# A two-product graph layer in float32: the order of its first chunks, the form of its first product, and the steps of its last panel

## What was changed

The first product is cut by the columns of adj in place of the parity of the tile: each tile is multiplied twice, each time with 256 of the 512 columns. Its bank is then 256 columns wide, and `flip_v` is two transposes of 128 x 128 in place of four products with a fold matrix. In the making of e the order of the steps is another, each chunk's transposes have a bank of their own, and the product by W is one matmul of 128 columns for two tiles, where there were two of 64. x's chunks are loaded between the first loads of adj, and small inputs go through other queues. The second product of the last panel is made in three steps (tiles 0 to 7 and 16 to 23; 8 to 15 and 24 to 31; 32 to 39), with the centering products between them; it waits until all pairs are turned. For the fifth group gamma is part of a second centering matrix. The diff, cut to its core:

```diff
-        fin_bank = [v_sum[0], v_sum[1], v_flip, spare, h_sum[0]]
+        flip_bank = [h_sum[0], h_sum[1], v_sum[1], v_flip, spare]
+        late = [v_sum[0], v_sum[1], v_flip, spare]
+        fin_bank = [h_sum[0], h_sum[1], late[0], late[1], late[2]]
+        fin_gamma_bank = late[3]
...
-            sp.dma_start(diag[:, 0:TU], diag_u.rearrange("(p t) -> p t", t=TU)).then_inc(diag_in, 16)
-            sp.dma_start(diag[:, TU:T], diag_i.rearrange("(p t) -> p t", t=TI)).then_inc(diag_in, 16)
-            for c in range(2, CHUNKS):
-                load_x(c)
+            for k in range(CHUNKS - 2):
+                load(0, k)
+                load_x(k + 2)
             for p in range(PANELS):
-                for k in range(GROUPS):
+                for k in range(CHUNKS - 2 if p == 0 else 0, GROUPS):
                     if p >= 2:
                         sp.wait_ge(step_done, 2 * (p - 2) + (1 if k < 2 * WIDE // LOAD else 2))
                     load(p, k)
...
             def add_h(c):
-                pool.wait_ge(product_taken, 2 * c + 2)
+                pool.wait_ge(product_taken, c + 1)
                 pool.wait_ge(hv_ready, c + 1)
                 nc.gpsimd.tensor_tensor(e[:, chunk(c), :], e[:, chunk(c), :], hv[:, chunk(c), :],
...
-            act.dma_start(par[:, 0, :], row_of(par_u).to_broadcast([P, 2])).then_inc(w_in, 16)
-            act.dma_start(par[:, 1, :], row_of(par_i).to_broadcast([P, 2])).then_inc(w_in, 16)
+            act.wait_ge(w_cleared, 1)
             for half in range(2):
-                act.dma_start(w_both[D * half:D * half + D, 0, :], W_u).then_inc(w_in, 16)
-                act.dma_start(w_both[D * half:D * half + D, 1, :], W_i).then_inc(w_in, 16)
+                act.dma_start(w_two[D * half:D * half + D, 0, D * half:D * half + D], W_u).then_inc(w_in, 16)
+            act.dma_start(diag[:, 0:TU], diag_u.rearrange("(p t) -> p t", t=TU)).then_inc(diag_in, 16)
+            act.dma_start(diag[:, TU:T], diag_i.rearrange("(p t) -> p t", t=TI)).then_inc(diag_in, 16)
+            for half in range(2):
+                act.dma_start(w_two[D * half:D * half + D, 1, D * half:D * half + D], W_i).then_inc(w_in, 16)
 
             act.wait_ge(eps_ready, 1)
...
             def take_turned(c):
                 act.wait_ge(rows_flipped, c + 1)
-                at_least(act, e_product, 2 * (c - 1))
-                nc.scalar.activation(turned[:, c % 2].rearrange("p k r -> p (k r)"), h_sum[c % 2][:],
+                at_least(act, e_product, c - 1)
+                nc.scalar.activation(turned[:, c % 2].rearrange("p k r -> p (k r)"), flip_bank[c][:],
                                      ACT.Relu).then_inc(turned_ready, 1)
...
                 nc.scalar.activation(hv[:, chunk(c), :], hv[:, chunk(c), :], ACT.Relu).then_inc(clipped, 1)
 
+            square(0)
             for c in range(CHUNKS):
-                square(c)
                 take_turned(c)
+                if c + 1 < CHUNKS:
+                    square(c + 1)
                 root(c)
                 clip(c)
 
             def take_v(p):
                 act.wait_ge(pair_added, PAIRS * (p + 1))
-                nc.scalar.copy(v_t[:], v_sum[p % 2][:]).then_inc(v_taken, 1)
+                nc.scalar.copy(v_t[:], v_sum[p % 2][:, 0:W // 2]).then_inc(v_taken, 1)
...
+            def fin_squares(m):
                 act.wait_ge(fin_centered, m + 1)
                 nc.scalar.activation(fin_square[:, m, :], fin_bank[m][:], ACT.Square).then_inc(fin_squared, 1)
+            def fin_root(m):
                 act.wait_ge(fin_var, m + 1)
                 nc.scalar.activation(fin[:, 1, m, :], fin[:, 0, m, :], ACT.Sqrt, bias=eps[:],
                                      scale=1.0 / D).then_inc(fin_std, 1)
+            for m in (0, 2):
+                fin_squares(m)
+                fin_squares(m + 1)
+                fin_root(m)
+                fin_root(m + 1)
+            fin_squares(TAIL)
+            fin_root(TAIL)
...
-                dve.wait_ge(dve_step, 2 * c + 1)
-                nc.vector.tensor_scalar(mean[:, chunk(c)], total[:, chunk(c)], 1.0 / D, None,
-                                        ALU.mult).then_inc(dve_step, 1)
-                dve.wait_ge(dve_step, 2 * c + 2)
...
             def take_product(c):
                 dve.wait_ge(gain_scaled, c + 1)
-                for odd in range(2):
-                    dve.wait_ge(e_product, 2 * c + odd + 1)
-                    nc.vector.tensor_tensor(e[:, chunk(c), :].rearrange("p (k o) d -> p o k d", o=2)[:, odd],
-                                            h_sum[2 + odd][:, 0:4 * D].rearrange("p (k d) -> p k d", d=D),
-                                            gain[:, chunk(c)].rearrange("p (k o a) -> p o k a", o=2, a=1)[:, odd]
-                                            .to_broadcast([P, 4, D]), ALU.mult).then_inc(product_taken, 1)
+                dve.wait_ge(e_product, c + 1)
+                nc.vector.tensor_tensor(e[:, chunk(c), :], h_sum[2 + c % 2][:].rearrange("p (t d) -> p t d", d=D),
+                                        over_d(gain[:, chunk(c)]), ALU.mult).then_inc(product_taken, 1)
...
             center_rows(0)
             center_rows(1)
             var(0)
-            dve.wait_ge(w_in, 6 * 16)
+            center_rows(2)
+            dve.wait_ge(par_in, 2 * 16)
             dve.wait_ge(diag_in, 2 * 16)
             for kind, part in ((0, slice(0, TU)), (1, slice(TU, T))):
                 last = nc.vector.tensor_scalar(diag[:, part], diag[:, part], par[:, kind, 0:1], par[:, kind, 1:2],
@@ -378,25 +401,24 @@
             last.then_inc(gain_ready, 1)
             dve.wait_ge(gain_ready, 1)
             inverse(0)
-            center_rows(2)
+            take_product(0)
             var(1)
-            take_product(0)
+            center_rows(3)
             inverse(1)
-            center_rows(3)
+            take_product(1)
             var(2)
-            take_product(1)
+            center_rows(4)
             inverse(2)
-            center_rows(4)
+            take_product(2)
             var(3)
+            turn(0, 0, 1)
             inverse(3)
-            take_product(2)
+            take_product(3)
             var(4)
+            turn(0, 1, 3)
             inverse(4)
-            turn(0, 0, 4)
-            take_product(3)
-            turn(0, 4, 8)
             take_product(4)
-            turn(0, 8, PAIRS)
+            turn(0, 3, PAIRS)
 
             dve.wait_ge(xr_ready, CHUNKS)
             for p in range(1, PANELS):
@@ -405,53 +427,68 @@
                 turn(p, WIDE_AT, NARROW_AT)
                 take_h(p - 1, 1)
                 turn(p, NARROW_AT, PAIRS)
-            take_h(PANELS - 1, 0)
-            take_h(PANELS - 1, 1)
-            for m in range(TAIL + 1):
-                squares = fin_square[:, m, :].rearrange("p (a d) -> p a d", d=D)
-                rows = fin_bank[m][:].rearrange("p (a d) -> p a d", d=D)
-                z = fin_z[:, m, :].rearrange("p (a d) -> p a d", d=D)
+            def take_part(banks, part, first, count):
+                dve.wait_ge(step_done, LAST_STEP + part + 1)
+                for g in range(G):
+                    rows = h_acc[:, first:first + count, g, :]
+                    sums = banks[g][:, 0:count * SQ].rearrange("p (t r) -> p t r", r=SQ)
+                    nc.vector.tensor_tensor(rows, sums, rows, ALU.add).then_inc(h_taken, 1)
+            def fin_sum(m):
                 dve.wait_ge(fin_squared, m + 1)
-                nc.vector.tensor_reduce(fin[:, 0, m, :], squares, AX_X, ALU.add).then_inc(fin_var, 1)
...
                 dve.wait_ge(fin_rstd, m + 1)
-                nc.vector.tensor_tensor(z, rows, over_d(fin[:, 2, m, :]), ALU.mult).then_inc(fin_scaled, 1)
-            z = fin_z[:, TAIL, :].rearrange("p (a d) -> p a d", d=D)
+                nc.vector.tensor_tensor(fin_z[:, m, :].rearrange("p (a d) -> p a d", d=D),
+                                        rows[:].rearrange("p (a d) -> p a d", d=D), over_d(fin[:, 2, m, :]),
+                                        ALU.mult).then_inc(fin_scaled, 1)
+            dve.wait_ge(h_taken, LAST_STEP * G)
+            take_part(h_sum, 0, 0, WIDE // 2)
+            fin_sum(0)
+            fin_sum(1)
+            fin_scale(0, fin_bank[0])
+            fin_scale(1, fin_bank[1])
+            take_part(late, 1, WIDE // 2, WIDE // 2)
+            fin_sum(2)
+            fin_sum(3)
+            fin_scale(2, fin_bank[2])
+            take_part(h_sum, 2, WIDE, NARROW)
+            fin_scale(3, fin_bank[3])
+            fin_sum(TAIL)
+            dve.wait_ge(gamma_centered, 1)
+            fin_scale(TAIL, fin_gamma_bank)
             dve.wait_ge(fin_scaled, TAIL + 1)
-            dve.wait_ge(norm_in, 2 * 16)
-            nc.vector.tensor_tensor(z, z, over_tiles(gamma[:], 8), ALU.mult).then_inc(fin_scaled, 1)
-            dve.wait_ge(fin_scaled, TAIL + 2)
...
+                                    fin_z[:, TAIL, :].rearrange("p (a d) -> p a d", d=D),
```

(137 more changed lines are left out.)

37 lines of the change are left out of this document (24 added, 13 removed).

## What the kernel has to compute

```python
def layernorm(x): m, v = mean(x), var(x); return (x - m) / sqrt(v + 1e-5)

h = maximum(layernorm(x), 0)
u = par_u[0] * par_u[1] * (diag_u[:, None] * h[:nu] @ W_u) + h[:nu]
i = par_i[0] * par_i[1] * (diag_i[:, None] * h[nu:] @ W_i) + h[nu:]
e = concatenate([u, i])                 # 5120 x 64
g = adj @ (adj.T @ e)                   # the two products
out = x + layernorm(g) * ln_gamma + ln_beta + h
```

## Where the time went without the edit

| what | value |
|---|---|
| time, median of 3 runs | 416.85 us (416.01 to 418.59) |
| the profiled execution's own time | 416.06 us |
| span of that execution | 414.3 us |
| busy TensorE / DVE / ACT / POOL | 384.1 / 291.3 / 60.7 / 38.0 us |
| first pair of panel 0 to its last, L463 | 14.86 to 49.41 us |
| first wide step, L487, begins | 52.31 us |
| the last panel's last pair is added | 373.63 us |
| DVE has turned the last pair, L355 | 377.95 us |
| four transposes of one chunk, L438, at 29.75 us | 0.60 us |
| granted TensorE clock, 20 to 30 / 30 to 40 / 40 to 50 us | 1.00 / 0.78 / 0.88 |
| TensorE busy in 60:95, 95:130 and 130:165 us | 35.00 of 35.00 us each |
| DVE busy in 95:130 us | 26.42 of 35.00 us |

### Profiler output for the unedited kernel

One profiled execution on the slowest core, in us unless ns is written; L12 is line 12 of the kernel. 1 busy time (PEld: TensorE's weight loads), 2 busy tenths in 40 slices (PEclk: granted clock), 3 DMA queues, 4 the chain that ended last, 5 costly groups with the idle time before them and its releaser, 6 DMA issues.

```text
span 414.3 us, 10511 instructions
## 1 busy us (share of the span) xinstructions
PE 384.1 (93%) x4868; PEld 165.9 (40%) x4868; DVE 291.3 (70%) x339; ACT 60.7 (15%) x152; POOL 38.0 (9%) x47
## 2 busy tenths in 40 slices
PE   3895999999999999999999999999999999998770
PEld 2342344343434434343443434344343434434370
DVE  4739985990994699199469919946991994694254
ACT  4220120040012004001200400120040022004021
POOL 4332940000000000000000000000000000000036
PEclk9997999999999999999999999999999999999995
DMA  7999995992997599299759929975992997000003
GB/s 211 387 387 387 386 387 200 387 387 75 368 385 264 174 387 386 75 369 387 261 180 385 387 70 371 386 258 179 387 386 70 372 388 256 2 2 2 2 11 117
DMA packets 55820, 108.31 MB, mean 261 GB/s; under 512 B 2752, under 2 KB 3776, under 8 KB 55776
## 3 DMA queue, kind: packets, MB, share of 16 engines
q1 hardware_dynamic: 55104, 107.51, 71.3%
q10 hardware_dynamic: 608, 0.07, 0.1%
q0 software_dynamic: 64, 0.07, 0.1%
HBM read 106.32 MB, written 1.31 MB: 260 GB/s over the span
## 4 chain that ended last, share of the span: by engine, by line
PE 88%; DVE 3%; POOL 3%; issue 2%; DMA 1%; ACT 1%; ACTq 1%; POOLq 0%; DVEq 0%
PE v_sum L463 42%; PE h_sum L487 34%; PE h_sum L502 9%; PE v_flip L470 3%; POOL work L252 1%; DMA w_both<-L_gnn_W_i_dram 1%; DVE work L355 1%; PE h_sum L451 1%; POOL xr L254 1%; DVE h_acc L368 0%; DVE e L346 0%; POOLq L43 0%; POOL e L231 0%; PE h_sum L438 0%; ACTq L261 0%
## 5 line engine op out<-in xcount | busy, mean ns | idle before, releaser
L355 DVE STREAM_TRANSPOSE work<-work 128x1024 f32<-128x1024 f32 x200 | 227.6, 1205 | 0.8 <-POOL xr L238 0.8
L463 PE MATMUL v_sum<-work,e 128*64 128x512 f32 x800 | 182.7, 606 | 0.1
L487 PE MATMUL h_sum<-work,v_rep 32*64 32x512 f32 x2560 | 139.9, 589 | 0.6 <-ACT v_rep L299 0.6
L368 DVE TENSOR_TENSOR h_acc<-h_sum,h_acc 128x512 f32<-128x512 f32 (+1 forms) x72 | 35.1, 550 | 94.3 <-PE h_sum L487 90.4
L463 PEld LDWEIGHTS v_sum<-work,e 128*64 128x64 f32 x800 | 55.1, 139 | 109.3 <-issue 108.1
L487 PEld LDWEIGHTS h_sum<-work,v_rep 32*64 32x64 f32 x2560 | 56.9, 132 | 82.1 <-issue 81.3
L294 ACT COPY v_t<-v_sum 128x512 f32<-128x512 f32 x10 | 5.9, 585 | 279.8 <-PE v_sum L463 279.8
L502 PE MATMUL h_sum<-work,v_rep 32*64 32x256 f32 x1280 | 37.1, 377 | 2.6 <-DVE h_acc L368 2.6
L252 POOL TENSOR_TENSOR work<-work,gamma 128x512 f32<-128x512 f32 x4 | 5.5, 1375 | 343.9 <-DVE work L420 343.9
L502 PEld LDWEIGHTS h_sum<-work,v_rep 32*64 32x64 f32 x1280 | 28.7, 131 | 14.7 <-issue 7.3
L305 ACT COPY v_rep<-v_flip 32x256 f32<-32x256 f32 x80 | 29.0, 363 | 1.2
(11 more groups left out here) (58 smaller groups left out, 83.9 us busy)
## 6 DMA issues: line engine op xcount, KB each, us to landing
work<-adj_dram SPq DMA_DIRECT2D x100, 1024.0 KB, 14.3
xr<-x_dram SPq DMA_DIRECT2D x5, 256.0 KB, 5.2
out_dram<-xr SPq DMA_DIRECT2D x8, 128.0 KB, 1.8
out_dram<-xr SPq DMA_DIRECT2D x1, 256.0 KB, 2.1
w_both<-L_gnn_W_u_dram ACTq DMA_DIRECT2D x2, 16.0 KB, 5.1
w_both<-L_gnn_W_i_dram ACTq DMA_DIRECT2D x2, 16.0 KB, 5.2
gamma<-L_gnn_ln_gamma_dram POOLq DMA_DIRECT2D x1, 32.0 KB, 5.2
beta<-L_gnn_ln_beta_dram POOLq DMA_DIRECT2D x1, 32.0 KB, 5.3
```

The source lines that it names most:

```text
L355: nc.vector.transpose(pair, pair).then_inc(pair_turned, 1)
L368: nc.vector.tensor_tensor(rows, sums, rows, ALU.add).then_inc(h_taken, 1)
L463: last = nc.tensor.matmul(v_sum[p % 2][D * h:D * h + D, :], e[:, 2 * u + h, :], work[:, p % 2, 2 * u + h, :], start=u == 0, stop=u == PAIR ...
L487: last = nc.tensor.matmul(h_sum[g][D * h:D * h + D, 0:WIDE * SQ].rearrange("d (t r) -> d t r", r=SQ), v_rep[SQ * g:SQ * g + SQ, s, jb, :], ...
```

## Timing with the edit

The kernel now needs 2.9% less time.

The changed kernel takes 405.17 us (median of 4 executions, 404.77 to 406.89), the kernel before 417.72 us in the same comparison (416.01 to 418.69): the ratio is 0.9712, with a 95% interval of 0.9665 to 0.9759. It is faster by 2.9%, about 12.5 us. One execution in the experiments (407.87 us, of the kernel that puts the first wide step ahead) was disturbed; it is left out of the median, and its profile is used only for what each engine waited for.

The account below looks back on a forecast made before the run. The prediction took TensorE to bound the kernel, with other engines setting the end only at both ends. Its sum was 416.85 - 7.5 + 5 - 9 - 3 = 402.4 us, so 402.5 us, range 395 to 411.

Parts of the forecast that it names:

- 9 us from the pipelined chunks: Start: with chunks pipelined, VectorE's idle time shrinks and the first wide step starts at 43, not 52.3 us: 9 us less.
- the 16th turn should come near 43 us, so the first wide step starts at 43: Start: VectorE's 16th turned pair near 43 us was taken to set the first wide step's start, before at 52.3 us.
- 7.5 us less for the transposes: flip_v, each panel: two transposes at 0.3 us replace 1.04 us, about 0.75 us less a panel, 7.5 us in all.
- 5 us more (0 to 8) for twice the instructions: First product: same streamed work, doubled instructions, 17.4 to 18.2 us a panel against 17.4; loss 0 to 8, likely 5 us.
- The 114 ns: First product: upper price of one 256-column instruction, scaled from the narrow step's 28.4 ns; half the old instruction is 109 ns.
- The strongest rival: First product: weight load and stream not overlapping, 137 ns each, 22 us a panel, about 443 us; chance of slower 0.08.
- about 3 us: Tail: POOL's groups begin earlier, leaving the narrow step, its centering and one group at the end: about 3 us less.
- the groups that POOL takes begin near 392: Tail: the groups POOL took from 400.10 us on were to begin near 392 us.
- the product's old 14.06 us: Tail: last panel's product waits for all pairs turned (377.95 us), 2 us later than it began, then runs 14.06 us.

## Looking back

### Why the prediction was right, and where its terms were off

The prediction was right: 402.5 us, range 395 to 411, faster; 405.17 us were measured, against 417.72 us before. The outcome is the sum of three separate gains. By the two traces they are 5.1 us at the start, 3.7 us in the steady panels and 1.8 us at the end; the largest, and so the main cause, is that the first wide step (the first part of the second product) begins at 47.17 and not at 52.31 us. The three make 10.7 us; the medians differ by 12.6 us, since the profiled execution of the kernel before was 1.7 us shorter than its median.

**The start, the largest: both things that the first wide step waits for come earlier, until loads and turns meet.** That step needs 16 pairs of tiles turned by VectorE, and TensorE must have done the work ahead of it, which in turn needs the 12th load of adj. Before, the 16th turn ended at 50.95 us and TensorE came at 52.31 us, after a wait of 4.71 us for a chunk's product. After, they are there at 47.13 and 47.05 us. Neither alone is the cause: with only TensorE's wait attacked in the old kernel, panel 0's first product ended 4.9 us sooner, the first wide step began 1 us sooner, released by the 16th turn, and the kernel took 419.61 against 416.93 us.

The prediction took 9 us from the pipelined chunks, by removing idle time of VectorE. That mechanism is there, but the changed kernel shows little of it. Before, VectorE idled 2.87, 2.35 and 4.13 us ahead of three chunks' reciprocals; after, 0.65, 0.49 and 1.58 us ahead of three products, but also 3.13 and 3.92 us earlier on, the second for x's third chunk. Up to the 16th turn its idle time fell by only 1.1 us, and the other 2.7 of 3.8 us are work that VectorE no longer has, above all a chunk's mean and subtraction in one instruction in place of two. With x and diag loaded in the old order the idle time up to the 16th turn fell from 14.9 to 8.4 us and that turn ended at 41.8 us, a little before the 43 us of the prediction.

What failed is the step "the 16th turn should come near 43 us, so the first wide step starts at 43". Its first half left out the later landing of the inputs (W at 14.72 in place of 8.85 us), which the change itself brings. Its second half left out the loads of adj that TensorE needs ahead of that step. The 12th load was used at 45.17 us after the change, and one comes every 2.7 us. With x and diag loaded in the old order W was there at 8.95 us, yet TensorE then waited for each load and the wide step began at 45.76 us, 4 us after the 16th turn; the kernel took 403.31 us. With the wide step also put ahead of panel 1's loads it began at 43.99 us in the one profile, again behind VectorE, and the kernel took 401.59 us. So in the program's order the loads hold the step to about 45 us, and 9 us could not be had there. The two last times differ from each other, and the first of them from 405.17 us, by less than is clear of noise; that the loads are the limit rests on what TensorE waited for.

The Trainium skill says on the page "DMA: Bandwidth & Descriptors", section "Issuing engines are not separate DMA queues", that transfers started by different engines run on the same 16 DMA engines and interleave. This case's traces agree: gamma and beta, issued by GpSimd in every kernel, landed after 7.0 and 8.7 us in the changed kernel and after 5.7 and 6.5 us in the one with x and diag in the old order, which issues them alike. W was issued from ScalarE in both kernels, and its median landing time grew from 5.2 to 9.5 us when loads of adj were issued between those of x and diag was put ahead of it on ScalarE. Which of the two did it for W was not tried apart.

**The steady panels: both terms right in sign, the price of the halves over-stated.** The prediction set 7.5 us less for the transposes against 5 us more (0 to 8) for twice the instructions. `flip_v` fell from 1.04 to 0.37 us, 6.7 us over ten panels. The doubled instructions cost 109.4 ns each against half of 217.5 = 108.8 ns, about 0.1 us a panel and 1 us in all. So the two terms together are -5.7 us, where the prediction had -2.5, and a panel period fell by 0.56 us. The eight periods of the changed kernel give 3.7 and not 4.5 us, since one of them was 0.7 us longer for a cause not found. The 114 ns were taken from the narrow step's 28.4 ns, with eight tiles of 32 rows side by side, times four; with two tiles of 128 rows the measured 109.4 ns lie below that, and why was not tried. The halves alone, on the old kernel, took 412.99 us against 417.02 us, 4.0 us less. The strongest rival, 137 ns an instruction and 443 us, needed weight loads that the stream does not hide; the 109.4 ns leave no room for it.

The Trainium skill's page "TensorE: Matmul & The Clock Gate", section "Back-to-back issue gap", gives for an isolated matmul at the full clock a gap of 262 cycles for 256 columns and 518 for 512, which at 2.4 GHz makes, as an estimate, 109.2 and 215.8 ns. This case's instructions took nearly the same, 109.4 and 217.5 ns; but they are halves of float32 matmuls with two tiles side by side, and no run here shows that the numbers meet for the page's reason. The same section's figure for a stream of weight loads and matmuls, about 131 ns at 512 columns, is not what the trace shows.

**The end: the gain is there, but an early wait cost most of it.** The prediction had about 3 us and the traces show 1.8; with the old end in the new kernel it took 408.5 us, 3.3 us more by the medians and 1.7 us by the spans. The step "the groups that POOL takes begin near 392", 8 us sooner, nearly held: they begin at 384.03 us, 16.1 us sooner, of which 8.9 us come from the start and the steady panels and 7.2 us from the new end. But POOL is then no longer what the end waits for; TensorE is. The prediction did count the later beginning (all turns must be done), but it took the product's old 14.06 us and nothing for the clock. TensorE stood idle for 3.49 us, the granted clock over the first of the three steps was 0.81 of full speed, and that step took 8.85 us. When each step waits only for the turns that it reads, the first took 7.17 us and the kernel 401.77 us, 3.4 us less. So the wait and the clock after it took about as much as the new end gave. The last product, with gamma in the matrix, took 2.98 us where its twin just before took 2.00, at a clock of 0.57; it stands at the very end, and whether VectorE's product by gamma (0.77 us before) would be cheaper there was not tried.

By the traces -9 was -5.1, -7.5 + 5 was -3.7 (-5.7 by the rows' prices) and -3 was -1.8. The steady panels gave more than forecast, the start and the end less, so the errors partly cancel, and part of the closeness of 402.5 to 405.17 us is luck.

### What to carry to other kernels

When an engine's wait is to be removed, list everything that the next shared point needs, each with its own earliest time: here TensorE's arrival, VectorE's 16th turn and the 12th load all lay within a few microseconds, so that removing one moved the wait to the next. When transfers are put in another order, look at what now lands later: here the late W and x gave VectorE new waits that ate most of what the pipelined chunks saved. A wait ahead of several steps should ask of each step only what that step reads, and an idle stretch on TensorE can also make the work behind it slower. Halving a matmul's columns while two column tiles run side by side was nearly free here (0.6 ns of 109.4 ns an instruction), and was worth it since it saved a folding product.

### What the runs showed of the hardware that was not expected

An idle TensorE can cost twice. After 3.49 us idle the next 256 instructions took 8.85 in place of 7.17 us, and after 3.92 us idle a wide step took 16.67 in place of 13.92 us; the granted clock was 0.81 over the one and 0.66 in the window around the start of the other, means between its two levels of 1.2 and 2.4 GHz. But the same wait does not always cost the same: ahead of the last narrow step TensorE was idle for 2.63 us in four of the kernels, and the step took 3.71 us at clock 1.00 in the kernel before and in the changed one with the old end, and 5.40 us at clock 0.68 in the old kernel with the halves and in the one with two products taken earlier. What decides between the two was not found. Waits of 0.36 to 0.83 us between pairs, one every 2.7 us, left the clock at 1.00. And the same pair of small products at the end cost 5.0 us in one kernel and 6.3 us in another, by where the clock fell.
